# Second layer's attention: the softmax's row sums from ScalarE's accumulators in place of a VectorE reduction

**Trace summary.** How to read it: one execution, slowest core, us unless ns; L and a number is a source line. 1 busy time by engine, 2 the same in 40 slices (tenths; PEclk the granted TensorE clock), 3 DMA queues, 4 the chain that set the end, 5 groups by cost and what they waited for, 6 DMA issues and landing times. The chain is left out here.

```text
span 2310.3 us, 43817 instructions
## 1 busy us (share of the span) xinstructions
PE 2128.1 (92%) x14547; PEld 1779.1 (77%) x14554; DVE 1875.6 (81%) x3860; ACT 1352.1 (59%) x3406; POOL 1309.6 (57%) x1973
## 2 busy tenths in 40 slices
PE   5989999899999988999998899999899999669998
PEld 2368888789888877888887788888788888346666
DVE  5876677699999989999998677777687887687997
ACT  2223454688888877888886433333445455686775
POOL 4923344388999978999997211110244445555444
PEclk9999999999999999999999999999899999899999
DMA  4211021310000020000000400000100000002010
GB/s 136 85 40 73 37 91 51 112 51 15 15 17 15 20 87 15 19 17 15 19 8 1 129 26 21 22 28 1 67 8 9 6 8 1 1 1 72 29 36 20
DMA packets 39934, 82.41 MB, mean 36 GB/s; under 512 B 6048, under 2 KB 25824, under 8 KB 35776
## 3 DMA queue, kind: packets, MB, share of 16 engines
q1 hardware_dynamic: 39712, 79.60, 10.4%
HBM read 67.00 MB, written 12.58 MB: 34 GB/s over the span
## 5 line engine op out<-in xcount | busy, mean ns | idle before, releaser
L1619 PE MATMUL bank<-l_wr,l_xq 128*128 128x256 f32 (+1 forms) x1024 | 212.9, 350 | 2.2 <-ACT l_raw L1727 1.3
L1004 PE MATMUL bank<-m_xr,m_wgr 128*128 128x512 f32 x864 | 209.8, 391 | 0.4 <-DVE m_xr L1126 0.4
L1004 PEld LDWEIGHTS bank<-m_xr,m_wgr 128*128 128x128 f32 x864 | 157.6, 188 | 30.5 <-issue 0.7
L1945 POOL TENSOR_TENSOR l_tiny<-l_tiny,l_minus_half 128x6 f32<-128x6 f32 x128 | 174.7, 1365 | 10.7
L1741 ACT ACTIVATE xn_T<-bank,l_head_b,l_head_w 128x512 f32<-128x512 f32 x128 | 99.6, 778 | 127.9 <-PE bank L1667 127.9
L1619 PEld LDWEIGHTS bank<-l_wr,l_xq 128*128 128x128 f32 x1024 | 157.4, 190 | 19.5 <-issue 2.7
L922 POOL TENSOR_TENSOR m_wgr<-m_wg,m_wgr 128x512 fp32r<-128x512 f32 x18 | 23.3, 1292 | 260.3 <-ACT m_wgr L911 260.3
L1656 PE MATMUL bank<-l_wpr,l_cat 128*128 128x256 f32 x1024 | 166.9, 305 | 0.8 <-POOL l_cat L1995 0.8
L1634 PE MATMUL bank<-xn_T 128*128 128x128 f32 x1024 | 140.9, 281 | 19.6 <-ACT xn_T L1713 18.3
L1634 PEld LDWEIGHTS bank<-xn_T 128*128 128x128 f32 x1024 | 129.6, 193 | 33.1 <-issue 26.4
L1727 ACT COPY l_raw<-bank 128x512 f32<-128x512 f32 x256 | 140.2, 611 | 24.3 <-PE bank L1625 16.5
(11 more groups left out here) (403 smaller groups left out, 6407.6 us busy)
## 6 DMA issues: line engine op xcount, KB each, us to landing
l_stage<-in_l_w SPq DMA_DIRECT2D x8, 1024.0 KB, 4.8
l_xs<-l_saved SPq DMA_DIRECT2D x25, 256.0 KB, 2.7
l_centred<-l_stage SPq DMA_DIRECT2D x6, 1024.0 KB, 4.1
l_stage<-l_centred SPq DMA_DIRECT2D x6, 1024.0 KB, 4.9
m_unsplit<-in_m_w SPq DMA_DIRECT2D x14, 384.0 KB, 3.4
m_wg<-in_m_gu SPq DMA_DIRECT2D x18, 256.0 KB, 2.7
x_norm<-in_ctxT_b SPq DMA_DIRECT2D x32, 128.0 KB, 2.0
l_stage<-in_l_wp SPq DMA_DIRECT2D x4, 1024.0 KB, 4.8
```

What stands on the lines that cost most here:

```text
L1004: r = e.matmul(banks[2 * (n % 2) + half][:, :], WGR[:, u % 2, a, k, half, :], XR[:, b, k, cols], start=k == 0 and m == 0, stop=k == KT - 1 ...
L1619: r = e.matmul(to, XQ[:, q % 2, v, k, :], WR[:, j, part, k, h0 * P:h1 * P], start=k == 0 and part == 0, stop=k == KT - 1 and part == 1)
L1945: pool_own.did(e.tensor_tensor(r0, var, minus_half[:, :], ALU.pow))
```

**Starting point.**

- median of 3 runs: 2311.08 us (2305.88 to 2316.23)
- profiled execution, span: 2310.3 us
- TensorE busy (PE): 2128.1 us, 92%
- VectorE busy (DVE): 1875.6 us, 81%
- ScalarE busy (ACT): 1352.1 us, 59%
- GpSimd busy (POOL): 1309.6 us, 57%
- exponentials of this attention (L1713): 512, first at 454.5 us, last at 1268.0 us, 377 ns each (median)

**Computes.**

```python
def _gqa(q, k, v):
    scale = 1.0 / np.sqrt(q.shape[-1])
    scores = jnp.einsum('bsghd,btgd->bghst', q, k) * scale
    p = jax.nn.softmax(scores, axis=-1)
    return jnp.einsum('bghst,btgd->bsghd', p, v)
...
q = _ln(_fp8_linear_pertensor(ln_out, wq, wq_scale, q_in_scale).reshape(b, s, g, hpg, d), qln_w, qln_b)
k = _ln(_fp8_linear_pertensor(ln_out, wk, wk_scale, k_in_scale).reshape(b, s, g, d), kln_w, kln_b)
v = _fp8_linear_pertensor(ln_out, wv, wv_scale, v_in_scale).reshape(b, s, g, d)
core = _gqa(q, k, v).reshape(b, s, nh * d)
...                       # xout: the same with the context's keys and values
catq = _div_clamp_fp8(jnp.concatenate([core, xout], axis=-1), proj_smooth)
return jnp.einsum('bsi,oi->bso', catq, wproj) * (proj_in_scale * proj_w_scale)
```

**Patch.** Each of the four exponentials of an item now also writes the sum of its row through `accum_out`. The reduction over the exponentials on VectorE goes away. The reciprocal, which stood behind the second part of the output's rounding and waited for the reduction, now stands directly behind the norming of the heads and waits for the exponentials.

```diff
                 for h in range(4):
-                    r = e.activation(PR[:, n % 2, h, :], pscore[:, h * P:(h + 1) * P], ACT.Exp, bias=negmax[:, n % 2, h:h + 1])
+                    r = e.activation(PR[:, n % 2, h, :], pscore[:, h * P:(h + 1) * P], ACT.Exp, bias=negmax[:, n % 2, h:h + 1],
+                                     accum_out=rowsum[:, n % 2, h:h + 1])
                 r.then_inc(s_exp.sem, 1)
...
-            def sum_probs(e, n):
+            def invert_sums(e, n):
                 e.wait_ge(*s_exp(n + 1))
-                if n >= 2:
-                    e.wait_ge(*s_prob(n - 1))
-                dve_own.did(e.tensor_reduce(rowsum[:, n % 2, :], PR[:, n % 2, :, :], AXX, ALU.add))
-                return dve_own.all()
+                e.reciprocal(rowsum[:, n % 2, :], rowsum[:, n % 2, :]).then_inc(s_inv.sem, 1)
...
                     if 0 <= s - 15 < N:
                         norm(e, s - 15)
+                    if 0 <= s - 17 < N:
+                        invert_sums(e, s - 17)
                     if 0 <= n < N and n % J == J - 1 and n >= N // 2:
                         q, b = n // J, n // J % B
                         e.wait_ge(*s_xadd(q + 1))
                         e.bn_stats(stats[:, b, :], X[:, b, :]).then_inc(bn.sem, 1)
-                    summed = sum_probs(e, s - 17) if 0 <= s - 17 < N else None
                     if out:
                         round_out(e, s - 19, 1)
-                    if summed:
-                        e.wait_ge(*summed)
-                        e.reciprocal(rowsum[:, (s - 17) % 2, :], rowsum[:, (s - 17) % 2, :]).then_inc(s_inv.sem, 1)
-                    if out:
                         round_out(e, s - 19, 2)
```

**Outcome.** The edit cost 1.1% of the run time.

| | before | after |
|---|---|---|
| median | 2308.48 us (2305.03 to 2316.23) | 2337.39 us (2332.27 to 2337.68) |
| ratio | | 1.0109, 95% interval 1.0091 to 1.0127 |
| profiled execution, span | 2310.3 us | 2335.9 us |
| VectorE busy | 1875.6 us | 1793.7 us |
| ScalarE busy | 1352.1 us | 1393.2 us |

The kernel became 1.1% slower. The attention of the second layer alone grew by (1292.5 - 454.2) - (1268.0 - 454.5) = 24.8 us, of the span's 25.6 us. So nothing else has to be explained.

What follows compares the result with a forecast made beforehand. TensorE was taken to bound the second layer's steady attention steps, with GpSimd and VectorE nearly full. A loss of 2 to 6 us, partly won back, gave 2311 + 3 = 2314 us, range 2298 to 2334.

Steps and rivals of the forecast that it cites:

- The likeliest case: Whole kernel: about the same time, 2311 + 3 = 2314 us; chance of "same" 0.57.
- A slower kernel: Whole kernel: the outcome of a slower time after the change, given a chance of 0.26.
- The size: Second layer's attention: four accumulator reads lengthen the exponentials from 1.00 to 1.55 us, 0.55 us more ScalarE a step.
- The overlap: ScalarE in each attention step: the added 0.55 us fits into the 1.11 us idle before the heads are put away.
- The slack: Probabilities' put-away to TensorE's values load: 0.52 us against 0.55 added, costing 0.03 to 0.1 us in half of 128 steps.
- The bound: Steady steps of the second layer's attention: TensorE bounds the time, busy 199.78 us of 200.
- VectorE: little gained: VectorE in each step: the removed 0.69 us reduction becomes a wait; only the later 0.17 us reciprocal is gone.
- a few microseconds won back: Stretches where VectorE also quantises x: the change may win back a few microseconds.
- The rival: TensorE waits every step for exponentials, put-away and values: 0.2 us x 128 = 26 us, 2337 us; slower overall 0.26.

**Why the prediction was mostly wrong: the added reads sat on the loop that frees the score bank.**

**Main cause.** The accumulator reads lengthen the four exponentials of an item from 1.00 to 1.37 us, and TensorE may write the next scores only when the last exponential has left the one bank that holds scores. Turning the heads, putting them away, exponentials, scores, values, output projection: that loop was 6.05 us long and is 6.41 us, and it sets the steady step. From 1000 to 1200 us TensorE's weight loads waited 17.8 us ahead of the scores, in place of 0.5, and no longer for GpSimd's probabilities. The stage grew by 24.8 us. With the reads alone added to the kernel before, into a tile nobody reads, it took 2336.29 us, 1.0099 of before, as with the whole change (2337.39 us, 1.0109). A copy of 0.40 us on ScalarE cost 29 us (2340.88 us against 2311.76) ahead of the exponentials and nothing (ratio 1.0001) behind them; ahead, the step grew to 6.46 us, by just the length of the copy.

**The outcome against the forecast.** The likeliest case was 2314 us, a change of 3 us; measured were 2337.39 us, 3.4 us above the top of the range of 2298 to 2334. A slower kernel had been given a chance of 0.26.

**The size: 0.55 us more of ScalarE a step.** Too large by a half: it was taken from an attention whose exponentials read another tile; here it is 1.37 - 1.00 = 0.37 us. Put on the right chain, the larger number would have given too slow a kernel.

**The overlap: the reads fit into the 1.11 us that ScalarE idles before the heads are put away.** This is the step that failed. ScalarE did idle there, 1.06 us a step on the mean from 1000 to 1200 us (35.1 us, 33 times), and still does, 1.09 us (33.9 us, 31 times). But that idle time lies after the exponentials, and waits for TensorE's heads, which wait for the scores, which wait for the exponentials. It is inside the loop, and grew no smaller when work was put into another part of the loop. Only when the exponentials were moved into this idle time, a step earlier in ScalarE's order, did they fit: 2297.02 us with all of the change's work.

**The slack: 0.52 us between the put-away of the probabilities and TensorE's load for the values.** It was real: the copy behind the exponentials fitted into it at no cost, and with the change it is still 0.53 us. But it was the second consumer's slack. The first one, the score matmul, waits on the same exponentials and had none: in the trace of before the exponentials ended at 1103.23 and its weight load began 0.12 us later; with the change it begins 0.11 us after the last accumulator read. The wait stands in the code of the score step (`e.wait_ge(*s_exp(n))`) and was not in the sum.

**The bound: TensorE, since it is busy 199.78 us of 200.** True in every second step only, the one of 6.21 us. The steps in which TensorE projects an item over x followed the loop, 6.05 us, though TensorE's own work in them is shorter: the kernel before with its exponentials a step earlier takes 5.84 us for such a step, and 2293.04 us in all, 0.8% less. The busy share did not show this.

**VectorE: little gained, the reduction becomes a wait.** Right. VectorE's busy time fell from 188.00 to 154.56 us in the steady 200 us, and its wait for the exponentials rose from 4.3 to 28.3 us. Nothing came of the freed time: with the exponentials off the loop the kernel takes 0.9937 of before with the change and 0.9922 without it. The early reciprocal is not what costs: with it back at its old place the kernel took 2345.27 us. Nor were a few microseconds won back where VectorE also quantises x: from 600 to 800 us TensorE did 1275 matmuls against 1278.

**The rival: exponentials, put-away of the probabilities and values as one chain, 0.2 us x 128, so 2337 us.** The time was met, by a chain of the right kind with a wrong last link. It named the values, which the copy behind the exponentials shows to have had room; the true link was the scores. That the size agrees is in part chance: the steady steps lost 0.28 us each, and where x is quantised as well (600 to 800 us) nearly nothing. There TensorE's loads had waited 14.7 us for GpSimd's probabilities; with the change they wait 6.0 us for them and 11.4 us, in place of 2.0, at the scores.

**What to carry to other kernels.**

Before work is added to an instruction, list everyone who waits for it, in the code, and look in the trace for the one that starts closest behind it; a buffer's next writer is such a waiter as much as its reader. An engine's idle time is room only for work that may run in just that time; idle time inside a loop of engines is not room for another link of it. A single buffer between two engines makes their times add up. A link of such a loop can be worth moving to where its engine waits anyway, though no work is saved: here one change of order gave 18.7 us (2311.76 - 2293.04).

**What the runs showed of the hardware.**

An exponential of 128 columns takes about the same with `accum_out` as without (374 and 377 ns, medians), and the accumulator is read by an instruction of its own, of 216 ns (median). From one exponential to the next it is 0.34 us in place of 0.25. So the cost lies in the four added reads, 0.37 us a step, and not in longer exponentials. The last read counts too: TensorE's load for the scores began 0.12 us after the last exponential without `accum_out`, and with it 0.20 us after the last exponential (1107.41 + 0.39 = 1107.80, then 1108.00), which is 0.11 us after its read. On the single exponential, the Trainium skill, "ScalarE: Activation LUTs", section "What ACT_TABLE_LOAD costs", gives about 280 ns + 0.833 ns a column where the bias is a per-partition operand, which would be 387 ns, an estimate from that page's figures; the trace agrees within 3%, with 377 ns.
